# Graph attention on eight cores: attention in units of one head chunk of four batches instead of one batch of sixteen heads

**Trace summary.** How to read it: one execution, slowest core, us unless ns; L and a number is a source line. 1 busy time by engine, 2 the same in 40 slices (tenths; PEclk the granted TensorE clock), 3 DMA queues, 4 the chain that set the end, 5 groups by cost and what they waited for, 6 DMA issues and landing times.

```text
span 266.4 us, 5693 instructions; the slowest of 8 cores (264.4 to 266.4 us)
## 1 busy us (share of the span) xinstructions
PE 251.4 (94%) x2066; PEld 202.9 (76%) x2066; DVE 204.2 (77%) x381; ACT 172.1 (65%) x641; POOL 63.1 (24%) x88
## 2 busy tenths in 40 slices
PE   7699999999999999999999999999999996989990
PEld 6588878788788788878788788878888874767770
DVE  2446679975959869595968969595977989999673
ACT  3477318774868467583767667484656869999920
POOL 1000140002065030303056030303013009309322
PEclk9799999999999999999999999999999999999998
DMA  7969910200130202023121203011020531000112
GB/s 144 302 206 208 253 32 14 80 2 0 51 89 31 91 0 91 0 54 117 43 78 53 89 1 91 0 43 50 27 64 2 140 119 42 2 0 4 41 45 113
DMA packets 12124, 18.72 MB, mean 70 GB/s; under 512 B 1600, under 2 KB 3648, under 8 KB 12096
## 3 DMA queue, kind: packets, MB, share of 16 engines
q1 hardware_dynamic: 12096, 18.36, 23.6%
HBM read 14.16 MB, written 4.19 MB: 69 GB/s over the span
## 4 chain that ended last, share of the span: by engine, by line
PE 81%; DVE 8%; ACT 4%; issue 2%; DMA 2%; POOL 0%; SPq 0%; POOLq 0%; DVEq 0%
PE kq_bank L705 31%; PE oy_bank L705 17%; PE pT_bank L705 14%; PE pT_bank L771 9%; PE scores L760 5%; PE oy_bank L784 4%; ACT probs L404 3%; DVE probs L522 3%; DVE neg_max L530 2%; DMA probsT<-xT 2%; ACT probsT L412 1%; DVE moments L571 1%; DVE probs L538 1%; DVE xT_lo L551 0%; PE kq_bank L784 0%
## 5 line engine op out<-in xcount | busy, mean ns | idle before, releaser
L404 ACT ACTIVATE probs<-probs,neg_max 128x128 f32<-128x128 f32 x256 | 99.0, 391 | 8.2 <-DVE neg_max L530 8.2
L522 DVE TENSOR_TENSOR probs<-scores,mask_add 128x512 f32<-128x512 f32 x64 | 40.9, 681 | 27.7 <-PE scores L760 26.8
L404 ACT ACTIVATION_READ_ACCUMULATOR probs<-probs,neg_max 128x1 f32 x256 | 48.5, 190 | 0.0
L412 ACT ACTIVATE probsT<-pT_bank 128x512 f32<-128x512 f32 x64 | 34.6, 593 | 12.0 <-PE pT_bank L771 12.0
L538 DVE TENSOR_TENSOR probs<-probs,inv_sum 128x512 f32<-128x512 f32 x56 | 40.2, 717 | 1.9
L530 DVE TENSOR_REDUCE neg_max<-probs 128x4 f32<-128x512 f32 x64 | 40.6, 675 | 0.0
L771 PE MATMUL pT_bank<-ident,probs 128*128 128x128 f32 x256 | 34.4, 277 | 2.3 <-ACT probsT L412 2.3
L397 ACT ACTIVATE k_all<-kq_bank,bk_col 128x512 f32<-128x512 f32 x14 | 9.6, 687 | 38.4 <-PE kq_bank L705 38.4
L771 PEld LDWEIGHTS pT_bank<-ident,probs 128*128 128x128 f32 x256 | 28.3, 140 | 7.1 <-issue 3.5
L326 POOL TENSOR_TENSOR var_eps<-mean_var,eps 128x1 f32<-128x1 f32 x16 | 3.5, 217 | 123.2 <-DVE mean_var L575 123.2
L705 PE MATMUL kq_bank<-xT_hi,wk_hi 128*128 128x512 f32 x56 | 22.7, 405 | 2.3 <-DVE xT_lo L507 2.2
(11 more groups left out here) (99 smaller groups left out, 466.3 us busy)
## 6 DMA issues: line engine op xcount, KB each, us to landing
rows<-x SPq DMA_DIRECT2D x16, 256.0 KB, 3.0
result<-rows SPq DMA_DIRECT2D x16, 256.0 KB, 2.0
probsT<-xT SPq DMA_DIRECT2D x8, 256.0 KB, 7.2
x_raw<-xT SPq DMA_DIRECT2D x8, 256.0 KB, 3.0
probs<-Wk SPq DMA_DIRECT2D x4, 256.0 KB, 6.8
probs<-Wq SPq DMA_DIRECT2D x4, 256.0 KB, 7.0
probs<-Wv SPq DMA_DIRECT2D x4, 256.0 KB, 4.2
adj_in<-adj SPq DMA_DIRECT2D x16, 64.0 KB, 2.7
```

The lines of the kernel that those rows point to most:

```text
L404: last = nc.scalar.activation(probs[two][:, h, :], probs[two][:, h, :], ACT.Exp, bias=neg_max[:, two, h:h + 1], accum_out=exp_sum[:, two, ...
L412: nc.scalar.activation(probsT[:, heads(c), :].rearrange("p h q -> p (h q)"), pT_bank[c % 2][:], ACT.Copy).then_inc(pT_ready, 1)
L522: nc.vector.tensor_tensor(probs[two][:, heads(c), :], scores[:, :, c * S:(c + 1) * S], mask_add[:, two, :].unsqueeze(1).broadcast_to([P, H ...
```

**Timings so far.**

| what | value |
|---|---|
| time, median of 3 runs | 269.22 us (269.21 to 270.26) |
| the profiled execution | 268.99 us |
| its span on the slowest core | 266.4 us (cores: 264.4 to 266.4) |
| busy: TensorE, VectorE, ScalarE, GpSimd | 251.4, 204.2, 172.1, 63.1 us |
| chain that ended last, by engine | TensorE 81%, VectorE 8%, ScalarE 4% |
| projections on that chain | 2.72 us for each 12 matmuls |
| one batch of the rest on TensorE | transposes 0.87 and 1.02 us, scores 1.10, attention product 1.01 |
| first projection starts | 8.97 us |
| one step of the main loop, start of K to start of K | 15.2 us |

**Task.**

```python
def _L0_gnn_ref(x, mask, Wq, bq, Wk, bk, Wv, bv, Wo, bo):   # x 128 x 128 x 512, 16 heads of 32
    q = heads(x @ Wq + bq)
    k = heads(x @ Wk + bk)
    v = heads(x @ Wv + bv)
    scores = jnp.einsum('bhqd,bhkd->bhqk', q, k) * scale
    scores = jnp.where(mask[:, None] == 0, -jnp.inf, scores)
    attn = jax.nn.softmax(scores, axis=-1)
    out = jnp.einsum('bhqk,bhkd->bhqd', attn, v)
    out = out.transpose(0, 2, 1, 3).reshape(b, s, D_MODEL)
    return out @ Wo + bo
x = _layernorm(x + _L0_gnn_ref(x, adj, ...), axis=-1)
```

**Modification.** The unit of attention becomes one chunk of four heads for all four batches of a group, u = 4 x group + chunk. K and Q are projected one unit ahead. V goes into seven slots, from five to three units ahead of the unit in which its group starts its attention, and the output projections of a group run during the next group. Each unit from the sixth on has two such projections (V or output, in the two transpose banks). The last four output projections are split by contraction chunk: chunks 0 to 2 are multiplied ahead of the last attention product, chunk 3 behind it. Buffers and loads move accordingly: K and Q cells shrink to two units, `oT` holds six units, four masks are kept per group, and the weights are loaded in another order. GpSimd no longer normalises probabilities in the last batches. LayerNorm's scaling (`result`) comes directly behind the mean and variance and no longer behind the softmax input.

```diff
-    AHEAD = GB
-    PROJECTIONS = NG * KC
-    TAIL = NB - GB
+    NU = NG * KC
+    V_SLOTS = 7
+    OT_SLOTS = 6
+    LAST = NU - 1
+    FINAL = NB - GB
...
+        def v_batch(u, slot):
+            r = u % KC
+            if u < 2:
+                b = 2 * u + slot
+            elif r == 3:
+                b = u + 2 + slot
+            elif (r, slot) in ((0, A), (2, B)):
+                b = u + 3 - r // 2
+            else:
+                return None
+            return b if b < NB else None
+
+        def o_batch(u, slot):
+            r = u % KC
+            if u >= KC and (r == 1 or (r, slot) in ((0, B), (2, A))):
+                return u - 4 + (r == 2 or (r, slot) == (1, B))
+            return None
...
# GpSimd
-            def normalise_late(b):
...
# VectorE, start and main loop
+            w_low(Q, 1)
+            dve.wait_ge(bq_ready, 1)
+            q_out(0)
+            for i in range(KC):
+                w_low(V, i)
             w_low(K, 2)
-            w_low(Q, 0)
+            w_low(Q, 2)
+            masked_maxima(0, 0)
+            masked_maxima(0, 2)
+            q_out(1)
...
+            for u in range(2, LAST):
+                if u > 2:
+                    evict(u - 1, B)
+                for b in o_batches(u - 1):
                     moments_of(b)
                     mean_and_variance(b)
+                for b in o_batches(u - 1):
                     result(b)
+                masked_maxima(u, 0)
+                masked_maxima(u, 2)
+                q_out(u + 1)
+                oT_low(u - 1)
+                normalise(u, 0)
+                normalise(u, 1)
+                evict(u, A)
+                normalise(u, 2)
+                normalise(u, 3)
...
+            for i in range(GB):
+                normalise(LAST, i)
+            oT_low(LAST, 0)
+            oT_low(LAST, 1)
+            for b in range(FINAL, NB):
+                residual(b)
+                moments_of(b)
+                mean_and_variance(b)
+                if b > FINAL:
+                    result(b - 1)
+            result(NB - 1)
...
# TensorE
+            def fill(u, slot):
+                if v_batch(u, slot) is not None:
+                    v_of(v_batch(u, slot), u, slot)
+                if o_batch(u, slot) is not None:
+                    upto(pe, pT_ready, GB * (u - 1) + 3 + slot)
+                    output_projection(o_batch(u, slot), slot)
...
-            for p in range(KC):
-                k_of(p)
-            for p in range(KC):
-                q_of(p)
-            v_of(0)
-            k_of(AHEAD)
+            k_of(0)
+            q_of(0)
+            k_of(1)
             scores_of(0)
-            q_of(AHEAD)
-            v_of(1)
-            for t in range(1, TAIL):
-                k_of(t + AHEAD)
...
+            q_of(1)
+            fill(0, A)
+            fill(0, B)
+            for u in range(1, LAST):
+                k_of(u + 1)
+                probs_transposed(u - 1, 0)
+                probs_transposed(u - 1, 1)
+                scores_of(u)
+                probs_transposed(u - 1, 2)
+                probs_transposed(u - 1, 3)
+                q_of(u + 1)
+                if u > 1:
+                    attention_out(u - 1)
+                fill(u, A)
+                fill(u, B)
+                if u == 1:
+                    attention_out(u - 1)
+            scores_of(LAST)
+            pe.wait_ge(q_ready, NU)
+            output_projection(FINAL, None, (0, 1))
+            for i in range(GB):
+                probs_transposed(LAST - 1, i)
+            attention_out(LAST - 1)
+            pe.wait_ge(masked, GB * NU)
+            for b in range(FINAL + 1, NB):
+                output_projection(b, None, (0, 1))
+            for b in range(FINAL, NB):
+                output_projection(b, None, (2,))
+            for i in range(GB):
+                probs_transposed(LAST, i)
+            attention_out(LAST, 0)
+            attention_out(LAST, 1)
+            for b in range(FINAL, NB):
+                output_projection(b, None, (3,))
```

More of the change, by code:

```diff
@@ L71, in gnn_attention @@
         xT_lo = [sb(f"xT_lo{i}", [P, KC, TOK], F32R) for i in range(2)]
-        k_all = [sb(f"k_all{i}", [P, KC, GB, S]) for i in range(2)]
-        q_all = [sb(f"q_all{i}", [P, KC, GB, S]) for i in range(2)]
-        v = sb("v", [P, 2, D])
+        k_all = sb("k_all", [P, 2, TOK])
+        q_all = sb("q_all", [P, 2, TOK])
+        v = sb("v", [P, V_SLOTS, D])
         probs = [sb(f"probs{i}", [P, H, S]) for i in range(2)]
         probsT = sb("probsT", [P, H, S])
[L79 to L83, removed]
+        oT_hi = sb("oT_hi", [P, OT_SLOTS, TOK], F32R)
+        oT_lo = sb("oT_lo", [P, OT_SLOTS, TOK], F32R)
+        rows = sb("rows", [P, ROW_SLOTS, D])
+        adj_in = sb("adj_in", [P, GB, S], I32)
+        mask_add = sb("mask_add", [P, 2, GB, S])
         ident = sb("ident", [P, P])
@@ L148, in chunk_cells @@
[L148 to L165, removed]
+            return rows[:, c, :] if g == 1 else x_raw[:, c % 2, :]
@@ new lines, in o_batches, with o_bank, oT_cells, ot_bank @@
+        def o_batches(u):
+            return [o_batch(u, slot) for slot in (A, B) if o_batch(u, slot) is not None]
+        def o_bank(b, slot=None):
+            if b < FINAL:
+                return pT_bank[slot][:]
+            return kq_bank[:] if b == FINAL else scores[:, b - FINAL - 1, :]
+        def oT_cells(u):
+            return oT_hi[:, u % OT_SLOTS, :], oT_lo[:, u % OT_SLOTS, :]
+        def ot_bank(half):
+            return scores[:, HC - 1, :] if half == 1 else oy_bank[:]
+        def ot_cols(half):
+            return slice(0, TOK) if half is None else slice(half * TOK // 2, (half + 1) * TOK // 2)
@@ L182, in oT_parts, with heads @@
[L182 to L190, removed]
+        def heads(i):
+            return slice(HC * i, HC * (i + 1))
         def upto(eng, semaphore, count):
@@ L195, in upto, with splits_x @@
                 eng.wait_ge(semaphore, count)
[L197 to L221, removed]
+        def splits_x(u):
+            r, g = u % KC, (u + 5) // KC
+            if not 2 <= g < NG or r not in (0, 3):
+                return []
+            return [(g, c) for c in ((0, 1) if r == 3 else (2, 3))]
         block = ctx.enter_context(nc.Block())
@@ L228, in load_x @@
             def load_x(g, c):
[L229 to L233, removed]
+                if g == 2 and c < 2:
+                    sp.wait_ge(w_lo_ready[O], c + 3)
+                elif g >= 2:
+                    sp.wait_ge(xT_lo_ready, KC * (g - 2) + c - 1)
+                sp.dma_start(x_staged(g, c), xT[g, c]).then_inc(x_loaded[g % 2][c], 16)
             def load_weight(w, dram, i):
@@ L252, in _ @@
                 load_x(0, c)
-            for i in range(1, KC):
-                load_weight(K, Wk, i)
+            load_weight(Q, Wq, 0)
             sp.dma_start(bk_col[:], bk).then_inc(bqk_loaded, 16)
             sp.dma_start(bq_col[:], bq).then_inc(bqk_loaded, 16)
[L257 to L261, removed]
+            load_weight(K, Wk, 1)
+            load_weight(Q, Wq, 1)
+            for b in range(GB):
+                load_adj(b)
             for i in range(KC):
@@ L285, in _ @@
[L285 to L294, removed]
+            load_weight(K, Wk, 2)
+            load_weight(Q, Wq, 2)
+            for c in range(KC):
+                load_x(1, c)
+            sp.wait_ge(w_lo_ready[K], 3)
@@ new lines, in _ @@
+            load_weight(K, Wk, 3)
+            sp.wait_ge(w_lo_ready[Q], 3)
+            load_weight(Q, Wq, 3)
+            for b in range(GB, 2 * GB):
+                load_adj(b)
+            sp.dma_start(bo_all[:], bo.partition_broadcast(P)).then_inc(bo_loaded, 16)
+            sp.wait_ge(w_lo_ready[K], 4)
+            load_weight(O, Wo, 0)
+            sp.wait_ge(w_lo_ready[Q], 4)
+            load_weight(O, Wo, 1)
+            sp.wait_ge(w_lo_ready[O], 1)
+            load_weight(O, Wo, 2)
@@ new lines, in _ @@
+            sp.wait_ge(w_lo_ready[O], 2)
+            load_weight(O, Wo, 3)
+            sp.wait_ge(xT_lo_first, 2 * KC)
+            for b in range(GB):
+                load_rows(b)
+            load_x(2, 0)
+            load_x(2, 1)
+            for u in range(3, NU):
+                if u >= KC and u + 4 < NB:
+                    load_adj(u + 4)
+                for b in o_batches(u - 1):
+                    store(b)
+                for g, c in splits_x(u):
+                    if c < 2:
+                        load_x(g, c + 2)
+                    elif g + 1 < NG:
+                        load_x(g + 1, c - 2)
+                if u + 1 < NB:
+                    load_rows(u + 1)
@@ L295, in _ @@
+            for b in range(FINAL, NB):
                 store(b)
             for slot in range(ROW_SLOTS):
-                sp.wait_ge(rows_stored[slot], 16 * len(range(slot, TAIL, ROW_SLOTS)))
-            for b in range(TAIL, NB):
-                sp.wait_ge(rows_stored[row_slot(b)], 16)
```

(218 more changed lines are left out.)

491 lines of the change are left out of this document (156 added, 335 removed).

**Outcome.** The kernel now needs 5.2% more time.

The changed kernel takes 283.87 us (median of 4 runs, 282.93 to 284.04) where the kernel before takes 269.74 us beside it: a ratio of 1.0515 (95% interval 1.0475 to 1.0554), slower by 14.1 us. The slowest core's span is 281.1 us instead of 266.4, and all eight cores lie between 278.8 and 281.1.

The account below looks back on a forecast made before the run. TensorE was taken to bound the kernel through the main loop. Gains of 5 us (end) and 2 (middle) against losses of 4 (LayerNorm) and 1.5 (start) were summed to about -1.7, giving 267.3 us, range 263.5 to 271.5.

Parts of the forecast that it names:

- Only time without TensorE work can be won or lost; the steady unit stays at 15.2 us: Main loop: TensorE always busy, its work unchanged; VectorE's 12 to 14 us fit within the 15.2 us unit.
- Less waiting in the last batches: End, from 211.99 us: TensorE waits fall from 7 to 8 us to 2 to 3, a gain of 5 us.
- A longer LayerNorm tail: After TensorE's end: four LayerNorms follow the last product, 10.4 us instead of 6.1, a loss of 4 us.
- At the start I count 1 to 2 us of waits: First softmax waits for V, K and Q weight splits on VectorE, V evictions queue behind: 1 to 2 us lost.
- The 2 us that the old loop waited in its middle go: Middle of the old loop: its 2 us of waits disappear, a gain of 2 us.
- The feared way to the other side: VectorE waits for GpSimd's deviation before masks, about 0.5 us per two-output-projection unit; with 3 us more at start, 272 us.
- -5 + 4 + 1.5 - 2: Terms in us: waits at the end, LayerNorm tail, waits at the start, old loop's middle waits; given as about -1.7.

**Why the prediction was wrong.**

The main cause of the loss is that Wo is loaded late through two staging buffers, in the middle of the run, with x of the next group behind it in the same buffers and ScalarE and VectorE, each in the order of its program, standing before these loads: 12.1 of the 14.7 us by which the spans differ. With Wo loaded early, and the V eviction and the rounding of x moved away from these loads, the kernel took 274.23 us instead of 283.87; with two weight splits moved behind the first softmax's masks and two V evictions earlier as well, it took 269.73, no different from the kernel before (ratio 1.0014, 0.9994 to 1.0034).

- **"Only time without TensorE work can be won or lost; the steady unit stays at 15.2 us": right for the unit, not for the rest.** The unit is 15.2 us after as before, with TensorE busy 20 of 20 us in every stretch from 80 to 240 us. But the work itself got longer where the granted clock was low: 4.0 of the 12.1 us lost in the middle are transposes, scores and a projection at 0.50.
- **Less waiting in the last batches, a gain of 5 us: right, a little too large.** TensorE's last matmul ends at 271.7 us, and from 241.04 on it had 27.2 us of work, so 3.4 us were waits instead of the 2 to 3 counted, where the kernel before had 7.6: a gain of 4.2.
- **A longer LayerNorm tail, a loss of 4 us: right, a little too large.** 9.4 us follow TensorE's end instead of 6.1 (10.4 were counted), a loss of 3.3. Gain and loss nearly cancel, as forecast: the end became 0.9 us better in all.
- **"At the start I count 1 to 2 us of waits": this is the step that failed.** It followed the V, K and Q weights through VectorE and stopped there. Wo, whose split comes at the end of unit 2, was not followed, and the sum has no term for it. Its last two chunks were asked for at 62 us and x of the next group after them, 3.7 and 4.1 us of loading in series, and both engines that feed TensorE stood before these loads with other work behind them. TensorE needed 17.4 us for 5.3 us of work, 12.1 us lost. That is read from the trace and confirmed by a run: with Wo loaded early and the V eviction and the rounding of x moved away from the loads, the stretch from unit 2's scores to the K projection of unit 4 took 24.0 us instead of 36.1. That run changed all three at once, and the four loads of rows between Wo and x went out sooner with it, so the share of each is not shown. The whole time fell by 9.6 us and not by 12.1, because in that execution more was lost ahead of the stretch.
- **The first 60 us were undersized too.** TensorE's waits between 18 and 46 us come to 4.7 us, where 1 to 2 were counted; against the kernel before, 3.6 us more were lost up to unit 3. One of the waits, 1.4 us, hangs on the landing of chunk 2 of the K and Q weights, whose split stood ahead of the first softmax on VectorE: it was 0.3 to 2.8 us in the other traces. Two more, 1.1 and 1.5 us, are behind V evictions that stand behind the normalising. With the split of Q's chunk 2 behind the masks and maxima of the first softmax, that of K's behind half of them, and two V evictions moved forward, the time fell from 274.23 to 269.73 us; the waits of 1.4 and 1.1 us were gone and the last was still 1.4 us, and what each of the two moves gave is not shown apart.
- **"The 2 us that the old loop waited in its middle go": wrong.** There were no such 2 us to win. Between 12.86 and 212 us the chain of the kernel before is TensorE but for one wait of 0.8 us, at 48.6. What else it lost lies ahead of that: the last 9 matmuls of its first projection ran at a low granted clock, in 3.89 us where 9 at full clock add 2.04. Start and middle together were forecast about to balance.
- **The feared way to the other side did not happen.** LayerNorm's scaling ahead of the masks, with its wait for GpSimd, cost nothing that shows: no wait of TensorE from 80 to 240 us.
- **The sum.** Its terms, -5 + 4 + 1.5 - 2, give -1.5 and not -1.7; the 0.2 us play no part. The forecast of 267.3 us and its range to 271.5 missed 283.87 although its terms for the loop and the end held, because the loads left out cost 12.1 us, where the whole sum was under 2.

One edit at a time did not show the cause. With the V eviction alone moved ahead, the kernel took 284.75 us, and the wait of 5.9 us came back as one of 10.4 us for ScalarE; with the rounding of x alone put later it took 283.25 us: the wait for the V eviction stayed, 6.8 us, and a new late load of x held the next unit. Two queues stood before the same series of loads, and each hid the other. Moving both and leaving Wo late was not run. An estimate from the rows of the changed kernel: ScalarE ended its rounding of Wo's last chunk at 67.05 us, 4.4 us after TensorE had begun to wait, with evictions behind it that TensorE needs after 1.6 us of work, so some 3 us of waiting would have stayed.

The granted clock fell to 0.50 while TensorE waited for those loads, and a projection of 2.75 us took 4.30. The Trainium skill, "TensorE: Matmul & The Clock Gate", section "HAM oscillation — how this bites in real kernels", says that a wait for data can throttle TensorE and that the work behind it then starts slow. By that the rows agree. Of the 12.1 us, 4.0 are work at the low clock: 1.5 of them ran while the load of x was still under way, and 2.5 came behind it, where they add to the path. With matmuls put into the waits the clock held through the first, but the time stayed (284.04 us), because a load ended last. The clock fell again in the second wait, so what holding it there would give was not shown.

**What to carry to other kernels.**

When a change reorders the start, follow every tensor that passes through a shared staging buffer to its last load, also those used late, and write down for each load which engine's split frees its buffer and which engine then stands before it. Here two loads in series, 3.7 and 4.1 us, each asked for only when the split before it had freed a buffer, held two engines in turn and cost TensorE 12.1 us. After moving one wait, look where it went before concluding that it cost nothing.

**What the runs showed that was not expected.**

- One early weight load landed 9.4 us after its issue on one slowest core (K chunk 2) and another 10.7 us on another (Q chunk 2), while the loads of x that ended a wait in the middle of a run took 2.8 to 6.4 us. The wait that the split of these chunks made on TensorE differed from 0.3 to 2.8 us between runs whose code up to there was the same in its order.
- The low clock lasted from about 65 to 79 us, longer than the waits themselves, and in the run with matmuls in the waits it fell later but fell all the same, at 74 us. In that run the transposes and scores ahead of the load that ended last were back at full clock, and no time was won by it.
- With the weight splits and V evictions of the start reordered, the eight cores of a run differed by 1.5 to 2.7 us over ten runs, where they had differed by 2.0 to 5.0 over four. That this comes from the order is not shown: with the V eviction alone moved in the changed kernel they differed by 1.7 to 2.8.
